# A graph network of four layers on eight cores: order of the moments, splits and trace pieces at the layer boundaries

## Chip, cores and metric

The kernel runs on the 8 NeuronCores of one Trainium2 chip. Each core has its own engines: TensorE (PE in the profile, PEld for its weight loads), VectorE (DVE), ScalarE (ACT), GpSimd (POOL) and SyncE (SP), which here only starts transfers. All cores run the same program on different data and do not exchange anything. The metric is the device time in microseconds of the slowest core.

## The reference

Input x has 16 graphs of 512 nodes with 128 features, and one adjacency matrix of 512 x 512. Four layers follow each other, each in the form below:

```python
h = jnp.maximum(_layernorm(x, axis=-1), 0.0)
x = x + _L0_gnn_ref(h, adj, ...)   # normalized adjacency, two linear maps, batch norm over all graphs
h = jnp.maximum(_layernorm(x, axis=-1), 0.0)
x = x + _L1_gnn_ref(h, adj, ...)   # two graph products, then LSTMs over windows of 1, 2, 3 and 4 nodes
h = jnp.maximum(_layernorm(x, axis=-1), 0.0)
x = x + _L2_gnn_ref(h, adj, ...)   # two graph convolutions
h = jnp.maximum(_layernorm(x, axis=-1), 0.0)
x = x + _L3_gnn_ref(h, adj, adj, ...)   # Chebyshev-like filter, attention with 4 heads, feed-forward
```

The layer norm in front of each layer is `(x - mean) / sqrt(var + 1e-5)` over the 128 features. Layer 3 needs the largest eigenvalue of the adjacency matrix. The kernel gets it by squaring a shifted matrix six times and applying the result to a start vector; at one of the squarings the matrix is scaled by its trace, so that its numbers stay in range.

## The kernel before

**Tiling.** A core owns 2 of the 16 graphs (OWN = 2); layer 0 needs all 16 on every core, since its batch norm runs over all of them, and the later layers work on the two own graphs k = 0 and 1. A graph's 512 nodes are NT = 4 tiles of 128 nodes on the partitions. HALF = 2 tiles are a half of a graph, so (k, half) names four pieces: (0,0), (0,1), (1,0), (1,1).

**Order.** It is written out by hand: every engine has one program of functions (`layer1`, `lstm`, `layer2` and so on), executed strictly in the order in which they are called, and semaphores connect the engines. An instruction that waits holds up everything behind it on its engine. No planner moves anything.

**A layer boundary.** At each of the three boundaries the same chain runs for each half. TensorE has transposed the layer's output into PSUM. VectorE adds it to X (`x_added`), takes the statistics of two tiles (`half_stats`, two instructions), makes mean and variance of them (`half_moments`: two aggregations, then VE and NMEAN, with a wait on the statistics in front and another in the middle). GpSimd raises the variance to -1/2 and multiplies for the bias (`pool_rstd`: lines 380 and 385). ScalarE normalizes two tiles with ReLU (`act_norm_half`, line 416). VectorE splits the result into a high and a low part (`half_split`: lines 1188 and 1190), and TensorE multiplies with the split adjacency matrix (`over_nodes_split`, lines 434 to 436: three matmuls for each of the four tiles). TensorE needs the first half of a graph to start, and the second half from its seventh matmul on. `halves_normed(layer, ln)` writes VectorE's order down for all three boundaries. Graph 0's product comes first, then (in layer 1) a squaring block or (in layer 2) transposes and a product for the eigenvector, then graph 1's product.

**Squaring blocks.** The six squarings are 24 blocks of four matmuls of 512 columns (`pe_block`, line 499; up to block 15 with a fifth small one, line 502), strewn over the program as filler for TensorE. A block goes to one of two PSUM banks and is evicted by ScalarE (`act_block`) or VectorE (`dve_block`). A block whose number is not the first or second of its squaring waits until the block two before it is evicted. Blocks 9 to 13 are in layer 1, 14 to 19 in the LSTM, 20 to 23 in layer 2 (E_LN1, E_LSTM, E_LN2).

**LSTM.** Ten cells (CELLS, n = 0 to 9) run over windows of 1 to 4 nodes, for both graphs in turn; slot 2n + k is cell n of graph k. Per slot TensorE does the input part (`x_part`, line 1604) and the recurrent part (`h_part`, line 1615), ScalarE the gates (line 724) and a tanh (line 730), VectorE the cell state (`cell_state`, lines 1229 to 1234) and the hidden state (`hidden`, line 1242). In the cells 6 to 9 each of these works on 128 columns.

**Trace.** Before blocks 20 to 23 the matrix' trace is taken: `dve_trace` multiplies the four diagonal tiles with the identity and sums along the row (line 539), TensorE sums over partitions with a product of four columns (`pe_norm`, line 518, in the PSUM bank of the odd blocks), then `dve_total`, `dve_inverse` and `dve_scale` give the factor (one column each), with which ScalarE evicts blocks 20 to 23. All of this hangs on cell 8 (TRACE_CELL).

Of the kernel before, what the change touches and what calls it, by code (L numbers as in the profile page):

```python
# [86 lines left out]

E_BN1, E_BN2, E_LN1, E_LSTM, E_LN2 = (0, 5), (5, 9), (9, 14), (14, 20), (20, 24)
NORMED = (5,)
TRACE_CELL = 8  # L90
LSTM_HALVES = [0, 2, 2, 0, 0, 2, 2, 0, 0, 0, 0, 2, 2, 0, 0, 0, 0, 0, 0, 0]
assert sum(LSTM_HALVES) == 2 * (E_LSTM[1] - E_LSTM[0])
BLOCKS_BY_DVE = [E_BN1[0] + 4, E_LN1[0] + NT] + list(range(*E_LSTM))
# [19 lines left out]
def build(nc, d, out):  # L113
    with ExitStack() as ctx:
# [398 lines left out]

        def pe_norm(pe, s):

            pe.wait_ge(e_trace, NORMED.index(s) + 1)
            wait_kept(pe, NT * s)
            t.matmul(bank(EIG[1])[:, 0:NT], ones[:], trace_parts, start=True, stop=True).then_inc(e_sum, 1)

# [13 lines left out]
                if n in BLOCKS_BY_ACT:  # L533
                    act_block(act, n)

        def dve_trace(dve, s):
            wait_kept(dve, NT * s)
            for m in range(NT):
                last = v.scalar_tensor_tensor(trace_rows[:, m, :], eig_src(s)[:, m, m * P:(m + 1) * P].bitcast(F32), 1.0, ident,
                                              ALU.mult, ALU.mult, accum_out=trace_parts[:, m:m + 1])  # L540
            last.then_inc(e_trace, 1)

        def dve_total(dve, s):
            dve.wait_ge(e_sum, NORMED.index(s) + 1)
# [25 lines left out]
        with nc.Block() as block:  # L570
# [38 lines left out]
            def _(act):  # L609
# [82 lines left out]
                    act_block(act, E_BN2[0] + 3)  # L692

                def layer1():
                    act_block(act, E_LN1[0])
                    act_norm_half(act, LN_L1, 0, 0)
                    act_block(act, E_LN1[0] + 1)
                    act_norm_half(act, LN_L1 + 1, 0, 1)
                    act_norm_half(act, LN_L1 + 2, 1, 0)
                    act_norm_half(act, LN_L1 + 3, 1, 1)  # L700
                    for k in range(OWN):
                        act.wait_ge(own_agg, k + 1)
                        a.activation(aggS[:, k, :], bank(3 * k + 1), ACT.Copy).then_inc(own_kept, 1)
                        if k == 0:
                            act_block(act, E_LN1[0] + 2)
                    for k in range(OWN):
                        act.wait_ge(g_w0, k + 1)
                        a.activation(h1H[:, k, :], bank(3 * k + 2), ACT.Relu).then_inc(g_h1h, 1)
                    act_block(act, E_LN1[0] + 3)
                    load_table(ACT.Sigmoid)  # L710
                    for k in range(OWN):
                        act.wait_ge(g_agg1, k + 1)
                        a.activation(aggS[:, k, :], bank(3 * k), ACT.Copy).then_inc(g_kept1, 1)
                    for k in range(OWN):
                        act.wait_ge(g_w1, k + 1)
                        a.activation(HF[:, k, :], bank(3 * k + 1), ACT.Relu).then_inc(hf_ok, 1)
# [245 lines left out]
            def _(dve):  # L962
# [229 lines left out]
                def halves_normed(layer, ln):  # L1192

                    half_stats(dve, ln, 0, 0)
                    x_added(layer, 0, 1)
                    half_moments(dve, ln)
                    half_stats(dve, ln + 1, 0, 1)
                    x_added(layer, 1, 0)
                    half_moments(dve, ln + 1)
                    half_stats(dve, ln + 2, 1, 0)  # L1200
                    x_added(layer, 1, 1)
                    if layer < 2:
                        half_stats(dve, ln + 3, 1, 1)
                    half_split(layer, 0, 0)
                    half_moments(dve, ln + 2)
                    half_split(layer, 0, 1)
                    if layer == 2:
                        half_stats(dve, ln + 3, 1, 1)
                    half_moments(dve, ln + 3)
                    half_split(layer, 1, 0)  # L1210
                    half_split(layer, 1, 1)
# [38 lines left out]
                def lstm():  # L1250
                    for n in range(len(CELLS)):
                        if n:
                            hidden(1, n - 1)
                        lstm_blocks(2 * n)
                        cell_state(0, n)
                        if n == TRACE_CELL:
                            dve_trace(dve, NORMED[0])
                        hidden(0, n)
                        lstm_blocks(2 * n + 1)
                        cell_state(1, n)  # L1260
                        if n == TRACE_CELL:
                            dve_total(dve, NORMED[0])
                            dve_inverse(dve, NORMED[0])
                            dve_scale(dve, NORMED[0])
                    x_added(1, 0, 0)
                    hidden(1, len(CELLS) - 1)
                    halves_normed(1, LN_L2)
# [202 lines left out]
            def _(pe):  # L1470
# [151 lines left out]
                def lstm():  # L1622
                    for n in range(len(CELLS)):
                        for k in range(OWN):
# [2 lines left out]
                            if CELLS[n][1]:  # L1627
                                h_part(k, n)
                            lstm_halves(2 * n + k)
                        if n == TRACE_CELL:  # L1630
                            pe_norm(pe, NORMED[0])
                    for k in range(OWN):
                        pe.wait_ge(l_h[k], len(CELLS))
                        transposes(bank_tiles(RING * k), [LG[:, k, i * P:(i + 1) * P] for i in range(NT)]).then_inc(rows_T, 1)
                        if k == 0:
                            pe_block(pe, E_LN2[0])

                def layer2():
                    pe_blocks(pe, (E_LN2[0] + 1, E_LN2[0] + NT))

                    def hn_T(k):
                        pe.wait_ge(x_ok, 2 * (OWN + k + 1))
# [291 lines left out]
```

## Time and profile before

| | |
|---|---|
| time, median of three runs | 312.35 us |
| time of the profiled execution | 312.29 us |
| its span on the slowest core (core 7) | 310.5 us |
| spans of the other cores | 308.6 to 310.4 us |
| TensorE busy | 293.3 us, 94% |
| VectorE busy | 210.6 us, 68% |
| ScalarE busy | 200.3 us, 65% |
| GpSimd busy | 91.2 us, 29% |

The profile records one execution with the start and duration of each instruction on each engine. The span runs from the first to the last instruction; the execution's time is 1.8 us longer, for what lies around it. Matmuls are pipelined, so neighbouring ones overlap in the timeline, and the same holds for short instructions on VectorE and ScalarE: the distance from start to start is what one costs the queue. A bracket such as `[1.20 <-DVE hnL L1190]` says how long the engine was idle before an instruction and which instruction released it. L with a number is the line of the kernel. The boundaries lie at 127 to 134 us (before layer 1), 202 to 207 us (before layer 2) and 228 to 234 us (before layer 3), the LSTM between 154 and 202 us.

### The profile page before, as it was taken

What the parts mean: (1) busy time and instruction counts of PE and PEld (TensorE: products, weight loads), DVE (VectorE), ACT (ScalarE), POOL (GpSimd) and SP (SyncE); (2) the same over time, 40 slices, a digit from 0 to 9 for tenths busy, and PEclk for the clock granted to TensorE, in tenths of its full rate; (3) what the DMA queues carried; (4) which work ended last, traced back from release to release, by engine and by line L of the source; (5) the groups of instructions that cost most, each with busy time, mean ns of one, the idle gap of its engine ahead of it and who ended that gap; (6) DMA issues with size and microseconds to landing.
All of it is one profiled execution on the core that took longest, in us unless ns stands there. A gap on an engine that the chain in (4) does not pass through costs nothing.

```text
span 310.5 us, 4982 instructions; the slowest of 8 cores (308.6 to 310.5 us)
## 1 busy us (share of the span) xinstructions
PE 293.3 (94%) x1651; PEld 215.4 (69%) x1651; DVE 210.6 (68%) x751; ACT 200.3 (65%) x428; POOL 91.2 (29%) x149
## 2 busy tenths in 40 slices
PE   8899999999998999989999999999989998999991
PEld 7776667667664444668568999867767866787781
DVE  0889976986576876741054656786556878899866
ACT  1667776569448886655375666675235379999850
POOL 0558987563100000320000011040022330285561
PEclk9999999999999999999999999999999999999998
DMA  6799900000000000000000000000000048400001
GB/s 187 184 324 313 342 2 1 1 0 2 0 0 0 0 2 2 0 0 2 0 0 0 2 0 1 2 1 0 2 1 0 2 100 200 109 2 2 1 3 68
DMA packets 4393, 14.43 MB, mean 46 GB/s; under 512 B 656, under 2 KB 1168, under 8 KB 3984
## 3 DMA queue, kind: packets, MB, share of 16 engines
q1 hardware_dynamic: 4368, 14.12, 16.1%
q8 instruction: 13, 0.21, 0.3%
q14 instruction: 12, 0.10, 0.1%
HBM read 10.45 MB, written 0.52 MB: 35 GB/s over the span
## 4 chain that ended last, share of the span: by engine, by line
PE 71%; ACT 12%; DVE 9%; DMA 2%; POOL 2%; issue 2%; POOLq 0%; DVEq 0%; ACTq 0%
PE PS L1544 9%; PE PS L1529 9%; PE PS L434 8%; PE PS L436 8%; PE PS L435 8%; PE PS L1604 8%; ACT SM L822 5%; ACT PT L834 4%; PE PS L499 3%; PE PS L450 3%; PE PS L1615 3%; PE PS L442 3%; DMA front<-in_front 2%; PE PS L1729 1%; PE PS L1474 1%
## 5 line engine op out<-in xcount | busy, mean ns | idle before, releaser
L380 POOL TENSOR_TENSOR AFFINE<-VE,MHALF 128x2 f32<-128x2 f32 (+3 forms) x36 | 32.2, 895 | 92.0 <-DVE NMEAN L372 46.3
L434 PE MATMUL PS<-mats,hnL 128*128 128x512 f32 x88 | 41.1, 467 | 3.2 <-DVE hnL L1190 2.9
L436 PE MATMUL PS<-mats,hnH 128*128 128x512 f32 x88 | 34.6, 393 | 0.0
L435 PE MATMUL PS<-mats,hnH 128*128 128x512 f32 x88 | 34.4, 391 | 0.0
L406 ACT ACTIVATE hn<-XR,AFFINE 128x128 f32<-128x128 f32 x56 | 23.1, 485 | 14.9 <-POOL AFFINE L393 14.8
L724 ACT ACTIVATE GA<-PS,GB 128x128 f32<-128x128 f32 (+3 forms) x72 | 25.6, 425 | 7.9 <-PE PS L1615 4.7
L1529 PE MATMUL PS<-aggS,W 128*128 128x512 f32 x64 | 30.0, 593 | 0.0
L499 PE MATMUL PS<-powers 128*128 128x512 f32 x96 | 28.5, 426 | 0.7 <-ACT powers L529 0.7
L1544 PE MATMUL PS<-hr,W 128*128 128x512 f32 x64 | 27.7, 593 | 0.2 <-ACT hr L682 0.2
L682 ACT ACTIVATE hr<-H,AFF 128x512 f32<-128x512 f32 x32 | 24.2, 805 | 3.1 <-PE PS L1544 2.6
L672 ACT ACTIVATE H<-PS,front 128x512 f32<-128x512 f32 x32 | 20.0, 676 | 8.4 <-PE PS L1529 8.4
L434 PEld LDWEIGHTS PS<-mats,hnL 128*128 128x128 f32 x88 | 16.6, 188 | 10.5 <-DVE hnL L1190 3.8
L1355 DVE CUSTOM_DVE_ANT_0 SM<-PS,adjN,NS 128x512 f32<-128x512 f32 x32 | 22.6, 746 | 1.7 <-PE PS L450 1.0
L822 ACT ACTIVATE SM<-SM,MN 128x512 f32<-128x512 f32 x32 | 22.7, 715 | 0.0
L1544 PEld LDWEIGHTS PS<-hr,W 128*128 128x128 f32 x64 | 12.1, 190 | 15.2 <-issue 12.6
L499 PEld LDWEIGHTS PS<-powers 128*128 128x128 f32 x96 | 17.1, 189 | 6.0 <-issue 1.4
L1084 DVE BATCH_NORM_STATS2 bst<-H 128x6 f32<-128x512 f32 x32 | 20.5, 680 | 0.5 <-ACT H L672 0.4
L435 PEld LDWEIGHTS PS<-mats,hnH 128*128 128x128 f32 x88 | 16.6, 188 | 6.0 <-issue 3.2
L878 POOL TENSOR_TENSOR hnL<-hn,hnH 128x512 fp32r<-128x512 f32 x13 | 16.8, 1291 | 11.2 <-DVE hnH L990 11.2
L436 PEld LDWEIGHTS PS<-mats,hnH 128*128 128x128 f32 x88 | 16.5, 188 | 3.9
L1053 DVE TENSOR_TENSOR aggS<-PS,dinvB 128x512 f32<-128x512 f32 x16 | 10.9, 683 | 11.6 <-PE PS L436 11.1
L450 PE MATMUL PS<-front,SM 128*128 128x128 f32 x128 | 16.9, 275 | 1.9 <-ACT PT L834 1.9
(274 smaller groups left out, 625.9 us busy)
## 6 DMA issues: line engine op xcount, KB each, us to landing
XR<-in_x SPq DMA_DIRECT2D x7, 512.0 KB, 13.0
W<-in_blocks SPq DMA_DIRECT2D x1, 3008.0 KB, 24.5
powers<-qk SPq DMA_DIRECT2D x12, 128.0 KB, 2.4
mats<-qk SPq DMA_DIRECT2D x12, 128.0 KB, 2.4
front<-in_front SPq DMA_DIRECT2D x1, 1112.5 KB, 7.7
adjN<-in_adjN SPq DMA_DIRECT2D x1, 1024.0 KB, 11.9
ROW<-in_rows SPq DMA_DIRECT2D x1, 704.0 KB, 17.0
X<-in_x SPq DMA_DIRECT2D x1, 512.0 KB, 8.6
```

The lines of the kernel that those rows point to most:

```text
L380: g.tensor_tensor(ln_of(RSTD, j), ln_of(VE, j), MHALF[:, 0:LN_TILES[j]], ALU.pow).then_inc(ln_rstd, 1)
L434: t.matmul(ps, low[:, m, :], matH[:, m, :], start=start and m == 0, stop=False)
L435: t.matmul(ps, high[:, m, :], matL[:, m, :], start=False, stop=False)
L436: last = t.matmul(ps, high[:, m, :], matH[:, m, :], start=False, stop=stop and m == NT - 1)
L450: last = t.transpose(ps[:, i, :], x, ident)
L499: last = t.matmul(bank(EIG[n % 2]), eig_src(s)[:, m, r * P:(r + 1) * P], eig_src(s)[:, m, :], start=m == 0, stop=m == NT - 1 and s >= DOUB ...
L682: a.activation(hr[:, i % 2, h, :], H1[:, h, b, :], ACT.Relu, bias=AFF[:, 2 + h:3 + h], scale=AFF[:, h:h + 1]).then_inc(hr_ok, 1)
L724: a.activation(GA[:, k, gate, 0:width], gate_bank(k, n, gate), ACT.Tanh if gate == 2 else ACT.Sigmoid, bias=GB[:, 4 * (p - 1) + gate:4 * ( ...
L822: a.activation(SM[:, q % 3, h, :], SM[:, q % 3, h, :], ACT.Exp, bias=MN[:, q % 3, h:h + 1], scale=-1.0, accum_out=SUM[:, q // 2, n % HEADS ...
L1529: last = t.matmul(bank(2 + 2 * (b % 2) + h), w("L0_W1", h), aggS[:, b % 2, :], start=True, stop=True)
L1544: last = t.matmul(to, w("L0_W2", h), hr[:, i % 2, h, :], start=h == 0, stop=h == 1)
L1604: last = t.matmul(gate_bank(k, n, gate), w("L1_Wih", 4 * (p - 1) + gate), src, start=s == 0 or j == 0, stop=s == 0)
```

## The change

- `halves_normed`: the moments of a half now stand directly behind its statistics, ahead of the addition for the next half. Graph 0's two splits, with the moments of (1,0) between them, now stand ahead of the addition and the statistics of half (1,1). The special order for the third boundary is gone; all three have one order.
- ScalarE's `layer1`: each of the first two normalizations is now ahead of the eviction of a squaring block (9 and 10) instead of behind it.
- Trace: the four multiplications are spread: two in slot 14 (cell 7, graph 0), one in slot 15 (cell 7, graph 1), one in slot 16 (cell 8, graph 0). TensorE's sum of the trace moves from behind cell 8 to between graph 0's and graph 1's part of cell 9; the reduction and the reciprocal go ahead of the hidden state of graph 0 in cell 9, the scale behind it.
- TensorE's block 21 (the second of E_LN2) moves from behind the transposes of graph 1 to ahead of them, directly behind block 20.

No instruction is added or removed.

```diff
--- before.py
+++ after.py
@@ -87,7 +87,7 @@
 
 E_BN1, E_BN2, E_LN1, E_LSTM, E_LN2 = (0, 5), (5, 9), (9, 14), (14, 20), (20, 24)
 NORMED = (5,)
-TRACE_CELL = 8
+TRACE_SLOTS = {14: (0, 1), 15: (2,), 16: (3,)}
 LSTM_HALVES = [0, 2, 2, 0, 0, 2, 2, 0, 0, 0, 0, 2, 2, 0, 0, 0, 0, 0, 0, 0]
 assert sum(LSTM_HALVES) == 2 * (E_LSTM[1] - E_LSTM[0])
 BLOCKS_BY_DVE = [E_BN1[0] + 4, E_LN1[0] + NT] + list(range(*E_LSTM))
@@ -513,7 +513,7 @@
 
         def pe_norm(pe, s):
 
-            pe.wait_ge(e_trace, NORMED.index(s) + 1)
+            pe.wait_ge(e_trace, NT * (NORMED.index(s) + 1))
             wait_kept(pe, NT * s)
             t.matmul(bank(EIG[1])[:, 0:NT], ones[:], trace_parts, start=True, stop=True).then_inc(e_sum, 1)
 
@@ -533,12 +533,12 @@
                 if n in BLOCKS_BY_ACT:
                     act_block(act, n)
 
-        def dve_trace(dve, s):
+        def dve_trace(dve, s, parts):
             wait_kept(dve, NT * s)
-            for m in range(NT):
+            for m in parts:
                 last = v.scalar_tensor_tensor(trace_rows[:, m, :], eig_src(s)[:, m, m * P:(m + 1) * P].bitcast(F32), 1.0, ident,
                                               ALU.mult, ALU.mult, accum_out=trace_parts[:, m:m + 1])
-            last.then_inc(e_trace, 1)
+            last.then_inc(e_trace, len(parts))
 
         def dve_total(dve, s):
             dve.wait_ge(e_sum, NORMED.index(s) + 1)
@@ -692,10 +692,10 @@
                     act_block(act, E_BN2[0] + 3)
 
                 def layer1():
+                    act_norm_half(act, LN_L1, 0, 0)
                     act_block(act, E_LN1[0])
-                    act_norm_half(act, LN_L1, 0, 0)
+                    act_norm_half(act, LN_L1 + 1, 0, 1)
                     act_block(act, E_LN1[0] + 1)
-                    act_norm_half(act, LN_L1 + 1, 0, 1)
                     act_norm_half(act, LN_L1 + 2, 1, 0)
                     act_norm_half(act, LN_L1 + 3, 1, 1)
                     for k in range(OWN):
@@ -1192,20 +1192,17 @@
                 def halves_normed(layer, ln):
 
                     half_stats(dve, ln, 0, 0)
+                    half_moments(dve, ln)
                     x_added(layer, 0, 1)
-                    half_moments(dve, ln)
                     half_stats(dve, ln + 1, 0, 1)
+                    half_moments(dve, ln + 1)
                     x_added(layer, 1, 0)
-                    half_moments(dve, ln + 1)
                     half_stats(dve, ln + 2, 1, 0)
-                    x_added(layer, 1, 1)
-                    if layer < 2:
-                        half_stats(dve, ln + 3, 1, 1)
                     half_split(layer, 0, 0)
                     half_moments(dve, ln + 2)
                     half_split(layer, 0, 1)
-                    if layer == 2:
-                        half_stats(dve, ln + 3, 1, 1)
+                    x_added(layer, 1, 1)
+                    half_stats(dve, ln + 3, 1, 1)
                     half_moments(dve, ln + 3)
                     half_split(layer, 1, 0)
                     half_split(layer, 1, 1)
@@ -1253,15 +1250,18 @@
                             hidden(1, n - 1)
                         lstm_blocks(2 * n)
                         cell_state(0, n)
-                        if n == TRACE_CELL:
-                            dve_trace(dve, NORMED[0])
+                        if 2 * n in TRACE_SLOTS:
+                            dve_trace(dve, NORMED[0], TRACE_SLOTS[2 * n])
+                        if n == len(CELLS) - 1:
+                            dve_total(dve, NORMED[0])
+                            dve_inverse(dve, NORMED[0])
                         hidden(0, n)
+                        if n == len(CELLS) - 1:
+                            dve_scale(dve, NORMED[0])
                         lstm_blocks(2 * n + 1)
                         cell_state(1, n)
-                        if n == TRACE_CELL:
-                            dve_total(dve, NORMED[0])
-                            dve_inverse(dve, NORMED[0])
-                            dve_scale(dve, NORMED[0])
+                        if 2 * n + 1 in TRACE_SLOTS:
+                            dve_trace(dve, NORMED[0], TRACE_SLOTS[2 * n + 1])
                     x_added(1, 0, 0)
                     hidden(1, len(CELLS) - 1)
                     halves_normed(1, LN_L2)
@@ -1627,16 +1627,16 @@
                             if CELLS[n][1]:
                                 h_part(k, n)
                             lstm_halves(2 * n + k)
-                        if n == TRACE_CELL:
-                            pe_norm(pe, NORMED[0])
+                            if k == 0 and n == len(CELLS) - 1:
+                                pe_norm(pe, NORMED[0])
                     for k in range(OWN):
                         pe.wait_ge(l_h[k], len(CELLS))
                         transposes(bank_tiles(RING * k), [LG[:, k, i * P:(i + 1) * P] for i in range(NT)]).then_inc(rows_T, 1)
                         if k == 0:
-                            pe_block(pe, E_LN2[0])
+                            pe_blocks(pe, (E_LN2[0], E_LN2[0] + 2))
 
                 def layer2():
-                    pe_blocks(pe, (E_LN2[0] + 1, E_LN2[0] + NT))
+                    pe_blocks(pe, (E_LN2[0] + 2, E_LN2[0] + NT))
 
                     def hn_T(k):
                         pe.wait_ge(x_ok, 2 * (OWN + k + 1))
```

## Rows read from the trace of the kernel before

**Rows 1.** The page, section 1: busy us (share of the span) xinstructions of each engine.

```profile
PE 293.3 (94%) x1651; PEld 215.4 (69%) x1651; DVE 210.6 (68%) x751; ACT 200.3 (65%) x428; POOL 91.2 (29%) x149
```

**Rows 2.** Chain that ended last, 127 to 134 us: start us, us, what.

```profile
130.98 0.60 ACT powers L529
```

**Rows 3.** Timeline, TensorE, first boundary: start us, us, engine line op, tiles, shapes, count [idle before].

```profile
133.18 0.50 PE L434 MATMUL PS<-mats,hnL 128*128 128x512 f32 x1 [1.20 <-DVE hnL L1190]
...
137.01 0.45 PE L434 MATMUL PS<-mats,hnL 128*128 128x512 f32 x1
...
138.45 0.39 PE L434 MATMUL PS<-mats,hnL 128*128 128x512 f32 x1
```

**Rows 4.** Timeline, TensorE, second boundary.

```profile
206.69 0.50 PE L434 MATMUL PS<-mats,hnL 128*128 128x512 f32 x1 [0.38 <-DVE hnL L1190]
...
210.92 0.39 PE L434 MATMUL PS<-mats,hnL 128*128 128x512 f32 x1
```

**Rows 5.** Timeline, TensorE, third boundary.

```profile
233.07 0.50 PE L434 MATMUL PS<-mats,hnL 128*128 128x512 f32 x1 [1.36 <-DVE hnL L1190]
```

**Rows 6.** Timeline, TensorE, the last steps of the LSTM.

```profile
193.52 1.06 PE L1615 MATMUL PS<-HB,W 128*128 128x128 f32 x8
...
195.31 1.06 PE L1615 MATMUL PS<-HB,W 128*128 128x128 f32 x8
196.61 0.38 PE L518 MATMUL PS<-tiny,ones 128*128 128x4 f32 x2 [0.24 <-DVE Dg L539]
196.85 1.14 PE L1604 MATMUL PS<-XW,W 128*128 128x128 f32 x8
197.82 1.06 PE L1615 MATMUL PS<-HB,W 128*128 128x128 f32 x8
```

**Rows 7.** Timeline, VectorE, the last steps of the LSTM.

```profile
193.62 0.29 DVE L1234 TENSOR_TENSOR CC<-IG,FC 128x128 f32<-128x128 f32 x1
194.29 0.29 DVE L1242 TENSOR_TENSOR HB<-GA,TC 128x128 f32<-128x128 f32 x1 [0.37 <-ACT TC L730]
...
195.62 0.28 DVE L539 SCALAR_TENSOR_TENSOR Dg<-powers,front 128x128 f32<-128x128 f32 x1
...
196.47 0.29 DVE L1242 TENSOR_TENSOR HB<-GA,TC 128x128 f32<-128x128 f32 x1
```

**Rows 8.** Timeline, VectorE, the three boundaries.

```profile
128.23 0.49 DVE L360 BATCH_NORM_STATS2 ST<-X 128x6 f32<-128x128 f32 x2
...
202.40 0.47 DVE L360 BATCH_NORM_STATS2 ST<-X 128x6 f32<-128x128 f32 x2
...
228.57 0.42 DVE L1173 SCALAR_TENSOR_TENSOR X<-PS,X 128x256 f32<-128x256 f32 x1 [5.18 <-PE PS L450]
229.03 0.49 DVE L360 BATCH_NORM_STATS2 ST<-X 128x6 f32<-128x128 f32 x2
229.43 0.41 DVE L1173 SCALAR_TENSOR_TENSOR X<-PS,X 128x256 f32<-128x256 f32 x1
229.75 0.24 DVE L367 BATCH_NORM_AGGREGATE MV<-ST 128x2 f32<-128x6 f32 x2
...
230.17 0.48 DVE L360 BATCH_NORM_STATS2 ST<-X 128x6 f32<-128x128 f32 x2
...
232.26 0.29 DVE L1188 CAST hnH<-hn 128x256 fp32r<-128x256 f32 x1
...
234.24 0.48 DVE L360 BATCH_NORM_STATS2 ST<-X 128x6 f32<-128x128 f32 x2
234.75 0.25 DVE L367 BATCH_NORM_AGGREGATE MV<-ST 128x2 f32<-128x6 f32 x2
```

**Rows 9.** Timelines of GpSimd and ScalarE, third boundary.

```profile
230.34 0.70 POOL L380 TENSOR_TENSOR AFFINE<-VE,MHALF 128x2 f32<-128x2 f32 x1 [21.13 <-DVE NMEAN L372]
...
231.35 0.88 ACT L416 ACTIVATE hn<-X,AFFINE 128x128 f32<-128x128 f32 x2 [2.58 <-POOL AFFINE L385]
```

**Rows 10.** Busy time of each engine by windows (length; PE, PEld, DVE, ACT, POOL busy; granted clock; DMA).

```profile
228.00:234.00 6.00, 4.30 (x33) 3.73 (x32) 4.98 (x26) 2.44 (x5) 2.41 (x5) 1.00 0.01 1
```

## The prediction

> **What bounds the kernel now.** I read the page first. TensorE is busy for 94% of the span [rows 1], so a change that moves only small VectorE and ScalarE work can pay only where TensorE stands still. The chain of waits shows one such place: in front of layer 1 it runs through an eviction of a squaring block at 130.98 [rows 2] and the normalization queued behind it on ScalarE. The timelines of the single engines then give four places and their sizes; the reader should look at the bracket that says how long TensorE was idle and for whom.
>
> First boundary (before layer 1): the product starts at 133.18 after 1.20 us of idleness, waiting for VectorE's low half of hn [rows 3]. Second (before layer 2): 0.38 us, behind squaring blocks that fill the time before it [rows 4]. Third (before layer 3): 1.36 us [rows 5]. Inside the LSTM: two neighbouring recurrent groups start 1.79 us apart (193.52 and 195.31), but the next comes 2.51 us later, at 197.82 [rows 6]. The reason is on VectorE: four multiplications for the trace stand between a cell state and the hidden state, which starts 2.18 us after the one before it (194.29 to 196.47) [rows 7] instead of 1.79; and the product that sums the trace waits for them at the head of TensorE's queue.
>
> **The boundary's queue before and after.** From the start of the first half's statistics to the start of the product the old order took 4.95 us at the first boundary (128.23 to 133.18), 4.29 at the second (202.40 to 206.69) and 4.04 at the third (229.03 to 233.07) [rows 3 to 5, 8]. The new order is the same at all three, so I lay it out by start-to-start distances on VectorE, all from the third boundary [rows 8]: addition to statistics 0.46 (228.57 to 229.03); statistics to an instruction that does not need them 0.40 (to 229.43); aggregation to what follows the moments 0.42 (229.75 to 230.17). Moments directly behind statistics exist once, in the last half: 234.24 to 234.75, 0.51. I take 0.51 and keep 0.40 as the other end. From the start of the split to TensorE it is 0.81 (232.26 to 233.07).
>
> New queue, from the statistics of half (0,0): 0.51 + 0.42 (moments) + 0.46 (addition) + 0.51 + 0.42 + 0.46 (half (0,1), and the addition for (1,0)) + 0.40 (statistics of (1,0)) = 3.18 to graph 0's split, + 0.81 = 3.99 to the product. Is hn there by 3.18? GpSimd's power starts 0.59 after the aggregation, ScalarE 1.01 after that, for 0.88 [rows 8, 9]: 0.51 + 0.59 + 1.01 + 0.88 + 0.02 = 3.01. So VectorE's own queue ends last, by 0.17 us. The old ScalarE order would have spoilt this at the first boundary, where the eviction at 130.98 would stand ahead of a normalization ready at 128.23 + 2.11 = 130.34; the change swaps these two. The eviction then starts near 131.1, which delays nothing, as the block that waits for it is issued only behind the first product.
>
> First boundary: 4.95 - 3.99 = 0.96 us. Second: 4.29 - 3.99 = 0.30. Third: 4.04 - 3.99 = 0.05.
>
> **What is late next.** The statistics of half (1,1) now stand behind graph 0's whole split. From the same origin: hn of (0,1) is there at 0.51 + 0.42 + 0.46 + 0.51 + 0.59 + 1.01 + 0.88 + 0.02 = 4.40; its split takes VectorE less than the 0.81 above, I take 0.70; then 0.46 to the statistics and 0.51 to the aggregation, 6.07; 0.59, 1.01, 0.90 to the split of (1,1), 8.57; 0.81 until TensorE may use it, 9.38. TensorE wants it in the middle of graph 1's product. At the first boundary that is 3.99 + 3.83 (graph 0's product and a block, 133.18 to 137.01) + 1.44 (six matmuls, to 138.45) = 9.26 [rows 3]: a stall of 0.12. At the second the transposes and the eigenvector product lie between (206.69 to 210.92, 4.23) [rows 4]: 3.99 + 4.23 + 1.44 = 9.66, 0.28 to spare. Behind the waiting split on VectorE stand the eigenvector's columns, which TensorE wants only behind graph 1's product. So the first boundary gives 0.96 - 0.12 = 0.84.
>
> **The trace.** Removed at the old place: 2.51 - 1.79 = 0.72 us [rows 6]. A multiplication costs 0.21 of VectorE (195.62 to 196.47 for four) [rows 7]. Between a cell state's last instruction and the hidden state lie 0.67 us (193.62 to 194.29), most of it a wait for ScalarE's tanh, whose own instruction before it takes another 0.21. Slot 14 gets two multiplications (0.42) and just fits, slots 15 and 16 get one. So ScalarE's tanh hides them; without that cover they would cost up to the old 0.72 together. The product that sums them moves behind graph 0's part of the last step and is no longer waited for, but it keeps its own time on a full TensorE: 196.61 to 196.85, 0.24 [rows 6] (bounds: nothing, if it slips into the pipeline, and 0.38, its whole length). Reduction and reciprocal go into the shadow of the last tanh of graph 0, the scale behind its last hidden state, where VectorE waits for gates; no row prices them there, and as operations on one column I put them below a multiplication each, 0 to 0.42 together, and take 0. Net gain 0.72 - 0.24 = 0.48, since graph 1's last step is the one delayed.
>
> **The squaring block moved ahead of graph 1's last transposes.** It delays these transposes by a few tenths at most, as they wait for graph 1's last hidden state in any case; the addition that reads them comes 2.3 us after the first statistics (0.51 + 0.42 + 0.46 + 0.51 + 0.42) and does not notice. ScalarE evicts the moved block before the first normalization is ready, so hn no longer stands behind it. The blocks now end earlier than VectorE is ready, so TensorE idles for about 1 us there instead of 0.38: the move makes the 0.30 above possible and is worth nothing more.
>
> **Sum.** 0.84 + 0.48 + 0.30 + 0.05 = 1.67 us. The profiled execution took 312.29 us (its span is 310.5) and the median is 312.35, so the two agree: 312.29 - 1.67 = 310.6. After the third boundary every wait is on another engine, none on a load with a start of its own, so the shift arrives at the end.
>
> The Trainium skill has a rule that gives another size: "VectorE: DVE Perf Modes", section "The DRAIN you can't avoid", says that a VectorE operation in any case starts only when the pipeline is empty and that a semaphore between two of them costs nothing extra. By it moments behind statistics would start after 0.40, too. The trace disagrees in the one place that shows it, 0.51 against 0.40 [rows 8].
>
> **Rivals.** (a) *The wait between statistics and moments is free.* For it: one pair of rows is thin evidence. The queue would be 3.77 and the last half 0.33 earlier (9.05 against 9.04 wanted, no stall): 1.18 + 0.48 + 0.52 + 0.27 = 2.45 us, time 309.8. (b) *Graph 1's last half comes 0.5 us later than laid out*, through slower GpSimd powers and ScalarE's evictions in between. It costs 0.50 at the first boundary and 0.22 at the second: 0.95 of gain left, 311.3. For it: the room is 0.3 us or less. Against: each step is a row of this trace. (c) *The trace gives back what it saved*, since the reduction and the reciprocal delay a hidden state: 0.48 lost, 311.1. Against: the shadow above. (d) *The gain does not reach the end*, the change does nothing: 312.3. (e) *The clock falls*, slower than before. TensorE's idleness at the second boundary grows from 0.38 to about 1 us. If the granted clock fell from 2.4 to 1.2 GHz there, the next product (2 x 1.44 = 2.88 us) would take up to twice as long: 310.6 + 2.9 = 313.5. It decides the sign once 1.67 us are lost, three fifths of that product. Against it: 1.36 us of idleness at the third boundary leave the clock at 1.00 [rows 5, 10].
>
> **How the numbers follow.** Forecast 310.6: 0.62, with its own range 310.2 to 311.0 (0 to 0.38 for the summing product, 0.1 us either way per boundary). (a) 0.10, (b) 0.12, (c) 0.08, (d) 0.05, (e) 0.03. The range takes in (a) to (c) and leaves out (d) and (e): 309.7 to 311.6. 2% of the time is 6.2 us, about what a measurement of this kernel can tell from no change; no case reaches it, (e) with more products at the lower clock comes closest. Faster by over 2%: 0.01; within: 0.97; slower: 0.02.
>
> **What would show it.** In the profile after: 3.99 us from statistics to product at each boundary, with 0.51 between statistics and aggregation; recurrent groups 1.79 apart throughout, with one gap of 0.24 ahead of graph 1's last step; a hidden state 0.67 behind its cell state in slots 14 to 16; a wait of about 0.1 in the middle of graph 1's product in layer 1 and none in layer 2. The prediction is wrong if TensorE stands longer in those products, if hn ends after VectorE is ready for it, or if the granted clock leaves 1.00 between 200 and 240 us.

## The result

The changed kernel takes 310.81 us, the kernel before 312.35 (medians of six runs each). The ratio is 0.9955, with a 95% interval of 0.9943 to 0.9966: 1.1 to 1.8 us faster, and within 2%. The forecast was 310.6 us. The profiled execution took 310.93 us, against 312.29 before. A few executions ran slow on the cores of one half of the chip (one of these six of the kernel before, 334.82 us, and later one of the changed kernel, 1655 us), and the ratios are made of the others.

The page of the profile after, its first line and the busy times (as [rows 1]):

```profile
span 309.1 us, 4984 instructions; the slowest of 8 cores (307.9 to 309.1 us)
...
PE 294.0 (95%) x1651; PEld 216.7 (70%) x1651; DVE 211.6 (68%) x751; ACT 200.5 (65%) x428; POOL 91.0 (29%) x149
```

TensorE executes the same number of instructions in a span that is 1.4 us shorter; the time in which it is idle fell from 17.2 to 15.1 us.

TensorE's timeline at the first boundary, after (columns as in [rows 3], to which it answers):

```profile
132.33 0.50 PE L434 MATMUL PS<-mats,hnL 128*128 128x512 f32 x1 [0.28 <-DVE hnL L1190]
...
136.18 0.45 PE L434 MATMUL PS<-mats,hnL 128*128 128x512 f32 x1
...
137.40 0.39 PE L436 MATMUL PS<-mats,hnH 128*128 128x512 f32 x1
137.81 0.50 PE L434 MATMUL PS<-mats,hnL 128*128 128x512 f32 x1
138.14 0.39 PE L435 MATMUL PS<-mats,hnH 128*128 128x512 f32 x1
...
139.39 0.66 PE L1567 MATMUL PS<-bias_rows,sum_rows 3*128 3x128 f32 x4
```

Graph 0's product starts at 132.33 with 0.28 us of idleness in front instead of 1.20. Then look at graph 1's product: its seventh matmul should follow 137.40 by 0.23 us, as 137.40 follows 137.17, but starts at 137.81, takes 0.50 instead of 0.39 and is followed only after 0.33 by the next one. From the start of graph 1's product (136.18) to the bias rows (139.39) pass 3.21 us; before it was 2.91, from 137.01 in [rows 3] to the same bias product, which the timeline of the kernel before has at 139.92:

```profile
139.92 0.66 PE L1567 MATMUL PS<-bias_rows,sum_rows 3*128 3x128 f32 x4
```

VectorE's timeline there, after (as the first boundary in [rows 8]):

```profile
128.34 0.49 DVE L360 BATCH_NORM_STATS2 ST<-X 128x6 f32<-128x128 f32 x2
128.86 0.25 DVE L367 BATCH_NORM_AGGREGATE MV<-ST 128x2 f32<-128x6 f32 x2
...
131.54 0.28 DVE L1188 CAST hnH<-hn 128x256 fp32r<-128x256 f32 x1
...
137.33 0.42 DVE L1190 TENSOR_TENSOR hnL<-hn,hnH 128x256 fp32r<-128x256 f32 x1
```

Statistics at 128.34, aggregation 0.52 later, the split at 131.54 (3.20 later), the product at 132.33 (3.99). The last line is the low half that the seventh matmul waited for: it ends at 137.75.

TensorE after, in the last steps of the LSTM and at the starts of the products of layer 2 and 3 (as [rows 6, 4, 5]):

```profile
194.79 1.06 PE L1615 MATMUL PS<-HB,W 128*128 128x128 f32 x8
...
196.58 1.06 PE L1615 MATMUL PS<-HB,W 128*128 128x128 f32 x8
197.47 0.28 PE L518 MATMUL PS<-tiny,ones 128*128 128x4 f32 x2
197.62 1.14 PE L1604 MATMUL PS<-XW,W 128*128 128x128 f32 x8
198.59 1.06 PE L1615 MATMUL PS<-HB,W 128*128 128x128 f32 x8
...
205.35 0.50 PE L434 MATMUL PS<-mats,hnL 128*128 128x512 f32 x1 [0.97 <-DVE hnL L1190]
...
231.73 0.50 PE L434 MATMUL PS<-mats,hnL 128*128 128x512 f32 x1 [1.31 <-DVE hnL L1190]
```

The recurrent groups are 1.79 us apart where 2.51 stood before; the trace's product at 197.47 starts without a wait and pushes the input part behind it by 0.15, and graph 1's recurrent group comes 2.01 after graph 0's. VectorE's first statistics at the second and third boundary, after (as in [rows 8]):

```profile
201.38 0.46 DVE L360 BATCH_NORM_STATS2 ST<-X 128x6 f32<-128x128 f32 x2
...
227.74 0.49 DVE L360 BATCH_NORM_STATS2 ST<-X 128x6 f32<-128x128 f32 x2
```

In the last step of graph 0 reduction and reciprocal stand between cell state and hidden state, which are 0.67 us apart as in the steps without them:

```profile
197.89 0.29 DVE L1228 TENSOR_TENSOR IG<-GA 128x128 f32<-128x128 f32 x1 [0.24 <-ACT GA L724]
198.15 0.29 DVE L1230 TENSOR_TENSOR FC<-GA,CC 128x128 f32<-128x128 f32 x1
198.47 0.29 DVE L1231 TENSOR_TENSOR CC<-IG,FC 128x128 f32<-128x128 f32 x1
198.68 0.15 DVE L545 TENSOR_REDUCE tiny<-PS 128x1 f32<-128x4 f32 x1
198.87 0.16 DVE L549 RECIPROCAL tiny<-tiny 128x1 f32<-128x1 f32 x1
199.14 0.39 DVE L1239 TENSOR_TENSOR LG<-GA,TC 128x128 f32<-128x128 f32 x1
```

From here on a boundary's queue is the time from its first statistics to the start of its product. The second and the third are 205.35 - 201.38 = 3.97 and 231.73 - 227.74 = 3.99 us, against 4.29 and 4.04 before. The windows around both, after (as [rows 10]: length, busy times, granted clock):

```profile
200.00:205.40 5.40, 4.43 (x24) 3.35 (x22) 5.08 (x25) 3.61 (x11) 1.83 (x4) 1.00 0.00 0
227.00:232.00 5.00, 3.35 (x27) 2.97 (x26) 4.42 (x23) 2.05 (x5) 1.82 (x4) 1.00 0.01 2
```

TensorE is idle for 0.97 us in front of the second product and for 1.31 us in front of the third, and the granted clock is 1.00 in both windows, the full 2.4 GHz.

Added up in distances, which do not depend on where a span begins:

| stretch | before | after | gain | forecast |
|---|---|---|---|---|
| statistics to product, layer 1 | 4.95 | 3.99 | 0.96 | 0.96 |
| that product to the bias rows behind graph 1's | 6.74 | 7.06 | -0.32 | -0.12 |
| graph 1's recurrent group of cell 8 (195.31; after 194.79) to the statistics of the second boundary | 7.09 | 6.59 | 0.50 | 0.48 |
| statistics to product, layer 2 | 4.29 | 3.97 | 0.32 | 0.30 |
| statistics to product, layer 3 | 4.04 | 3.99 | 0.05 | 0.05 |

That is 1.51 us; the stretches in between are the same within 0.05 each. These rows are of the slowest core of each profile, but the other cores agree: the first queue is 3.99 to 4.00 us on all eight cores (4.92 to 4.95 before), the second 3.96 to 3.98 (4.29 to 4.30), the third 3.99 to 4.00 (4.03 to 4.04). From the first statistics of the first boundary to those of the second pass 73.01 to 73.05 us (74.13 to 74.20 before), and from there to those of the third 26.31 to 26.36 (26.63 to 26.66). Behind the third boundary the cores of one execution differ by up to 0.6 us, in both kernels.

### The profile page after: what moved, and what is told of

Read it like the earlier page. It is cut to its first block, busy times and chain, and to the rows that moved or that the text cites. A ratio compares the mean times of both kernels' runs of the same rounds, so it can differ in the third digit from the quotient of the medians.

```text
span 309.1 us, 4984 instructions; the slowest of 8 cores (307.9 to 309.1 us)
## 1 busy us (share of the span) xinstructions
PE 294.0 (95%) x1651; PEld 216.7 (70%) x1651; DVE 211.6 (68%) x751; ACT 200.5 (65%) x428; POOL 91.0 (29%) x149
## 4 chain that ended last, share of the span: by engine, by line
PE 73%; ACT 10%; DVE 10%; DMA 3%; issue 1%; POOL 1%; POOLq 0%; DVEq 0%; ACTq 0%
PE PS L1544 9%; PE PS L1529 9%; PE PS L1604 9%; PE PS L434 8%; PE PS L436 8%; PE PS L435 8%; ACT SM L822 5%; PE PS L1615 4%; ACT PT L834 4%; PE PS L450 3%; PE PS L499 3%; PE PS L442 3%; DMA front<-in_front 3%; DVE ST L360 1%; PE PS L1729 1%
```

## The experiments

Each kernel is the changed one or the one before with the edit shown. The chip and the hour shift the kernel before between 312.05 and 314.88 us, so I compare ratios to the kernel before on the same chip (the changed kernel: 0.9955), and read the mechanism from distances in the profiles.

### The parts one by one

**Boundaries only.** The kernel before with the new `halves_normed` and ScalarE's new order in `layer1`; trace and block 21 as before.

> The kernel before with the new order of the boundaries on VectorE and ScalarE only; trace and squaring block 21 stay where they were. Theory (terms add, and the block stands in front of graph 0's normalization at the second boundary): first boundary gains 0.64 (0.96 less the 0.30 that the profile after shows inside graph 1's product), third 0.05, but the second nothing, since ScalarE evicts block 21 ahead of the first normalization, as in the profile before, and hn comes 0.3 us later than VectorE could use it. Sum 0.7 us, time 311.65. Rival (the block is not in the way): the second boundary gains its 0.30 here as well, 311.35.

Measured: 0.998 (0.9971 to 0.9989), 311.47 us against 312.05. From the first statistics to the bias rows of layer 1 it takes 11.05 us (before 11.69), the second queue 4.30, the third 4.00. The theory holds, and the rival falls: without the moved block the second boundary gains nothing.

**Trace only.** The kernel before with the new trace part.

> The kernel before with the trace part only (pieces spread, product moved to the last step). Theory: recurrent groups 1.79 us apart, one gap of 0.22 before graph 1's last step, statistics of the second boundary 0.50 earlier than before, all else unchanged: 311.85. Rival (the trace gives back what it saved, because the squaring blocks behind it set the second boundary): no gain, 312.35.

Measured: 0.9982 (0.9973 to 0.9990), 311.52 against 312.05 us. The statistics of the second boundary come 6.58 us after graph 1's recurrent group of cell 8, where 7.09 stood before; the second queue stays at 4.30. The time is 0.53 us lower, so that the 0.5 us arrive at the end.

**Block 21 back.** The changed kernel with

```diff
-                            pe_blocks(pe, (E_LN2[0], E_LN2[0] + 2))
+                            pe_block(pe, E_LN2[0])
...
-                    pe_blocks(pe, (E_LN2[0] + 2, E_LN2[0] + NT))
+                    pe_blocks(pe, (E_LN2[0] + 1, E_LN2[0] + NT))
```

> The changed kernel with block 21 back behind graph 1's transposes. Theory: hn of the first half ends about 0.3 us later at the second boundary, its queue goes from 3.97 to about 4.27 us, time 0.3 above the changed kernel, 311.1. Rival (the move is worth nothing by itself): same as the changed kernel, 310.8.

Measured: 0.9963 (0.9950 to 0.9976). The time alone can't tell it from the changed kernel; the profile can: the second queue is 4.29 us, not 3.97, and from the first statistics of the second boundary to those of the third it takes 26.62 to 26.64 us on all eight cores, not 26.31 to 26.36. So the 0.3 us are still there at the end of layer 2. ScalarE's and VectorE's timelines in this kernel:

```profile
203.28 0.19 ACT L526 ACTIVATION_READ_ACCUMULATOR powers<-PS,tiny 128x1 f32 x1
203.37 1.80 ACT L416 ACTIVATE hn<-X,AFFINE 128x128 f32<-128x128 f32 x4
...
204.27 0.29 DVE L1188 CAST hnH<-hn 128x256 fp32r<-128x256 f32 x1 [0.22 <-ACT hn L416]
```

The reading of block 21's row sums is directly in front of the normalization (203.37), which had its factors ready at 202.86, and VectorE stands still for 0.22 us before the split. The three parts add up: 0.20% and 0.18% from the first two, and with 0.1% for the 0.32 us of this one 0.48%, against 0.45% for the whole.

**ScalarE's old order in layer 1.** The changed kernel with

```diff
-                    act_norm_half(act, LN_L1, 0, 0)
                     act_block(act, E_LN1[0])
-                    act_norm_half(act, LN_L1 + 1, 0, 1)
+                    act_norm_half(act, LN_L1, 0, 0)
                     act_block(act, E_LN1[0] + 1)
+                    act_norm_half(act, LN_L1 + 1, 0, 1)
```

> The changed kernel with ScalarE's old order in layer 1 (evictions of blocks 9 and 10 ahead of the normalizations). Theory: the first normalization starts behind the eviction, 1.1 us later, graph 0's product about 0.9 us later, so that nearly the whole gain of the first boundary is gone; the wait inside graph 1's product stays at 0.1 to 0.3: time 0.6 to 0.9 above the changed kernel, 311.4 to 311.7. Rival (VectorE's order alone brings the gain, the swap is free either way): same as the changed kernel, 310.8.

Measured: 0.9984 (0.9975 to 0.9993), 0.9 us above the changed kernel. TensorE in this kernel, where the first statistics start at 127.89:

```profile
132.84 0.51 PE L434 MATMUL PS<-mats,hnL 128*128 128x512 f32 x1 [1.20 <-DVE hnL L1190]
```

The first queue is back at 4.95 us with 1.20 us of idleness, and graph 1's product still has its gap, so the stretch from the first statistics to the bias rows (at 139.82) is 11.93 us: longer than before the change (11.69). Without the swap VectorE's new order costs 0.24 us in layer 1. The swap without the new order was not run; in the kernel before VectorE stood still for ScalarE only 0.30 us ahead of its first split, so by that row it would have brought 0.3 us at most.

### What was lost inside graph 1's product

**The changed kernel again**, as the base for the next three. On this chip both kernels were slower by 2.5 to 2.8 us (last section).

> The changed kernel once more, beside the next three on the same chip: ratio to the kernel before 0.9955 as at first, 1.4 us faster. In the profile statistics to product 3.99, 3.97 and 3.99 us at the three boundaries, and 0.3 us lost inside graph 1's product in layer 1.

Measured: 0.9963 (0.9950 to 0.9976). Queues of 3.99, 3.97 and 3.99 us, graph 1's product to the bias rows 3.20.

**The addition first.** The changed kernel with

```diff
                     half_moments(dve, ln + 2)
-                    half_split(layer, 0, 1)
                     x_added(layer, 1, 1)
+                    half_split(layer, 0, 1)
                     half_stats(dve, ln + 3, 1, 1)
```

> The changed kernel, but the addition for half (1,1) stands ahead of the split of half (0,1) on VectorE, at all boundaries. VectorE stands still 0.2 us there for hn, and the addition fills that. Theory (the 0.3 us inside graph 1's product in layer 1 are a wait for half (1,1), whose chain starts too late): its statistics start 0.3 us earlier, its low half is there 0.15 us before TensorE wants it, the product runs without a gap (2.91 instead of 3.21 us), time 0.3 us below the changed kernel. Half (0,1) becomes ready at about the moment when TensorE wants it, so a new wait of up to 0.1 is possible in graph 0's product. Rival (that loss is made up by the waits behind it, ScalarE's evictions of layer 1 being the real bound): the gap goes and the time stays.

Measured: 0.9960 (0.9947 to 0.9973), 313.54 against 313.65 us. TensorE's timeline around the seventh matmul of graph 1's product in this kernel:

```profile
136.63 0.40 PE L436 MATMUL PS<-mats,hnH 128*128 128x512 f32 x1
136.86 0.43 PE L434 MATMUL PS<-mats,hnL 128*128 128x512 f32 x1
137.13 0.40 PE L435 MATMUL PS<-mats,hnH 128*128 128x512 f32 x1
...
138.38 0.66 PE L1567 MATMUL PS<-bias_rows,sum_rows 3*128 3x128 f32 x4
```

The gap is gone (136.86 follows 136.63 by 0.23), and from the start of graph 1's product (135.42) to the bias rows it is 2.96 instead of 3.20 us. What stayed is a few hundredths behind the seventh matmul (0.27 to its successor), where the data come just in time. From the first statistics to the bias rows it is 10.82 instead of 11.04: 0.22 us, of 0.3 expected. The time moves the same way by 0.1 us, which these runs cannot resolve. How far the 0.22 get can be read on cores 2 and 3, whose clock stayed at 1.00 in this profile: there the first statistics of the second boundary come 72.83 and 72.82 us after those of the first, against 73.01 to 73.05 in the changed kernel's first profile. The gain is still there behind the LSTM.

**Bias rows first.** The changed kernel with graph 0's four bias products ahead of graph 1's product in `layer1`; `bias_rows_of(k)` stands for the loop over the four products of graph k, whose lines are left out here:

```diff
...
+                    pe.wait_ge(rank1_ok, 1)
+                    bias_rows_of(0)
                     over_nodes_split(bank(4), hnH[:, 1], hnL[:, 1], pe=pe, parts=2).then_inc(own_agg, 1)
-                    pe.wait_ge(rank1_ok, 1)
                     for k in range(OWN):
...
+                        if k:
+                            bias_rows_of(k)
```

> The changed kernel, but TensorE does the four small products with the bias rows of graph 0 in layer 1 (0.59 us) ahead of graph 1's product instead of behind it. Theory: TensorE then wants half (1,1) 0.6 us later, later than it is ready; the gap of 0.3 us goes, time 0.3 us below the changed kernel. Rival as for the kernel beside it: the time stays.

Measured: 0.9951 (0.9937 to 0.9965), 313.20 against 313.65 us. TensorE in this kernel, the sixth and the seventh matmul of graph 1's product:

```profile
137.40 0.39 PE L436 MATMUL PS<-mats,hnH 128*128 128x512 f32 x1
137.62 0.39 PE L434 MATMUL PS<-mats,hnL 128*128 128x512 f32 x1
```

Graph 1's seventh matmul no longer waits, and the linear map behind both comes 11.40 us after the first statistics, 11.63 in the changed kernel: again 0.23. Both edits take the wait away by different means, one by an earlier half, one by a later want, and give the same.

### What the trace cost

**All four pieces in slot 14.** `TRACE_SLOTS = {14: (0, 1, 2, 3)}`.

> The changed kernel, but all four trace multiplications stand in slot 14; the product stays at the last step. This takes the cover of ScalarE's tanh away: the hidden state of that slot starts 0.4 us later than without them, as at the old place. Theory as in the prediction (without the cover they cost up to 0.72 us again): a recurrent group comes later than 1.79 us, time up to 0.7 above the changed kernel. Rival (only the product that waited at the head of TensorE's queue cost time; TensorE needs a hidden state 0.4 us or more after it is there): groups stay 1.79 apart, time that of the changed kernel.

Measured: 0.9965 (0.9952 to 0.9978), the changed kernel beside it 0.9963. VectorE in this kernel, the cell state's last instruction and the hidden state behind the pieces, then TensorE's recurrent group of graph 1 in cell 7 and that of graph 0 in cell 8, which reads the hidden state:

```profile
193.39 0.29 DVE L1231 TENSOR_TENSOR CC<-IG,FC 128x128 f32<-128x128 f32 x1
...
194.44 0.28 DVE L1239 TENSOR_TENSOR HB<-GA,TC 128x128 f32<-128x128 f32 x1
```

```profile
193.28 1.06 PE L1615 MATMUL PS<-HB,W 128*128 128x128 f32 x8
...
195.07 1.06 PE L1615 MATMUL PS<-HB,W 128*128 128x128 f32 x8
```

The hidden state starts 1.05 us behind its cell state instead of 0.67 and ends at 194.72. TensorE begins the group that reads it at 195.07, 1.79 us after the one before, as if nothing had happened. The prediction's price for the missing cover, up to 0.72, is refuted: it is nothing.

**The changed kernel a third time**, as the base for the next three; only its time is used.

> The changed kernel a third time, beside the next three on the same chip: ratio to the kernel before 0.9955 to 0.9965.

Measured: 0.9950 (0.9936 to 0.9964).

**Spread only.** The changed kernel with `pe_norm` behind cell 8 again, and `dve_total`, `dve_inverse` and `dve_scale` behind graph 1's cell state of cell 8; the pieces stay in slots 14 to 16.

> The changed kernel, but the product that sums the trace, the reduction, the reciprocal and the scale are back at their old places (behind cell 8); the four multiplications stay spread over slots 14 to 16. Theory (what cost time was the product waiting at the head of TensorE's queue): the multiplications are done before TensorE comes to it, it costs 0.22 us there as at the new place, time that of the changed kernel. Rival (the move is needed): part of the old 0.72 us is back, time 0.3 to 0.5 above it.

Measured: 0.9949 (0.9936 to 0.9962). TensorE at the old place of the product:

```profile
194.35 1.06 PE L1614 MATMUL PS<-HB,W 128*128 128x128 f32 x8
195.24 0.28 PE L518 MATMUL PS<-tiny,ones 128*128 128x4 f32 x2
195.38 1.14 PE L1603 MATMUL PS<-XW,W 128*128 128x128 f32 x8
196.36 1.06 PE L1614 MATMUL PS<-HB,W 128*128 128x128 f32 x8
```

The product starts 0.89 us behind the group, without a wait, and pushes the input part by 0.15; the group behind comes 2.01 us after, as in the changed kernel.

**Move only.** `TRACE_SLOTS = {16: (0, 1, 2, 3)}`: the pieces at their old place, the product in the last step.

> The changed kernel, but the four multiplications are together at their old place (slot 16); the product stays in the last step. Theory: graph 0's hidden state of cell 8 comes 0.4 us later, but TensorE needs it 0.3 to 0.7 us after that, and the product finds the pieces done: groups 1.79 us apart where the clock is full, time that of the changed kernel; spreading the pieces is worth nothing by itself. Rival (the prediction's reading, the pieces delay the recurrent group): time 0.4 us above it.

Measured: 0.9951 (0.9938 to 0.9964). VectorE's cell state and hidden state around the four pieces, and TensorE's groups:

```profile
194.37 0.29 DVE L1231 TENSOR_TENSOR CC<-IG,FC 128x128 f32<-128x128 f32 x1
...
195.43 0.29 DVE L1239 TENSOR_TENSOR HB<-GA,TC 128x128 f32<-128x128 f32 x1
```

```profile
194.27 1.06 PE L1615 MATMUL PS<-HB,W 128*128 128x128 f32 x8
...
196.06 1.06 PE L1615 MATMUL PS<-HB,W 128*128 128x128 f32 x8
```

The hidden state is as late as in the kernel before (1.06 us behind the cell state), and the groups are 1.79 us apart. So each half of the trace change alone gives the whole gain, and the other half then adds nothing (the statistics of the second boundary come 6.58 to 6.59 us after graph 1's group of cell 8 in both kernels and in the changed one): what cost time was that the product came to the head of TensorE's queue before the pieces were done.

### A version with both moves

**The addition first, and in layer 3 the first split ahead of the statistics of (1,0):**

```diff
                     x_added(layer, 1, 0)
-                    half_stats(dve, ln + 2, 1, 0)
+                    if layer < 2:
+                        half_stats(dve, ln + 2, 1, 0)
                     half_split(layer, 0, 0)
+                    if layer == 2:
+                        half_stats(dve, ln + 2, 1, 0)
                     half_moments(dve, ln + 2)
-                    half_split(layer, 0, 1)
                     x_added(layer, 1, 1)
+                    half_split(layer, 0, 1)
```

> The changed kernel with two more moves on VectorE: the addition for half (1,1) ahead of the split of half (0,1) at all boundaries, and at the third boundary graph 0's first split ahead of the statistics of half (1,0). Theory: the first gives 0.22 us as in the earlier run; the second starts the third product as soon as hn is there, 3.82 instead of 3.99 us after the first statistics, 0.17 us. Time 0.4 us below the changed kernel, ratio to it 0.9988. Rival (the later statistics of graph 1's halves make TensorE wait in graph 1's product of layer 3): the third queue shortens and the time stays at 0.2 below.

Measured: 0.9946 (0.9931 to 0.9960), 310.39 us against 310.62 for the changed kernel and 312.14 for the one before: the lowest median of its chip, though its difference to the changed kernel is smaller than the intervals. The expectation was 0.4 us below the changed kernel, and half of that came. The first part is there in full: from the first statistics of the first boundary to those of the second it takes 72.78 to 72.81 us on all eight cores, 0.22 less than in the changed kernel. The third queue is 3.84 us. TensorE there:

```profile
230.69 0.50 PE L434 MATMUL PS<-mats,hnL 128*128 128x512 f32 x1 [1.17 <-DVE hnL L1190]
...
232.19 0.60 PE L450 MATMUL PS<-front,hn 128*128 128x128 f32 x4
232.63 0.51 PE L434 MATMUL PS<-mats,hnL 128*128 128x512 f32 x1
232.97 0.40 PE L435 MATMUL PS<-mats,hnH 128*128 128x512 f32 x1
...
234.23 0.50 PE L1719 MATMUL PS<-bias_rows,minus_rows 2*128 2x512 f32 x1
```

Most of the 0.15 us of the third queue is given back at once: the seventh matmul of the product (232.63) starts 0.44 behind the transposes, where it was 0.36 in the changed kernel, and its successor follows after 0.34, not 0.32; over the whole product (to the rank-one product at 234.23) 3.54 us instead of 3.42. Of 0.15 us gained 0.12 went, inside graph 0's product and not in graph 1's, where the expectation had looked. The 0.22 and the 0.03 left make 0.25 us, and the median is 0.23 lower.

## Why the prediction was right, and where it was not

*The queue of the boundary.* 3.18 to the split and 3.99 to the product were forecast, 3.20 and 3.99 measured in layer 1, 3.97 and 3.99 for the product in the others. Moments directly behind their statistics start after 0.50 to 0.53 us in all nine pairs, not 0.40, so rival (a) falls, and with it for this stretch the rule of the Trainium skill, "VectorE: DVE Perf Modes", section "The DRAIN you can't avoid", that a semaphore between two operations costs nothing extra: each of these pairs paid 0.12 us here. The 0.40 is measured with another kind of instruction behind the statistics, so the 0.12 alone could also lie in the kind. But the cell state shows the same sign between instructions of one shape: FC, which does not need IG, starts 0.26 us behind it (197.89 to 198.15), and CC, which needs both, 0.32 behind FC (to 198.47).

*ScalarE's swap* was read rightly as a condition of the first boundary's gain: the changed kernel without it stands 0.9 us higher.

*What is late next: the mis-sized term.* The stall in graph 1's product was put at 0.12 us, and it was 0.30. Two parts: the half was ready at 9.47 us after the first statistics (forecast 9.38) and wanted at 9.29 (9.26), so that TensorE waited 0.18; and the first matmul behind a wait starts its successor after 0.33 instead of 0.23 us, 0.10 to 0.11 more, which the sum did not have. At the head of graph 0's product the same price had been paid before and after and cancelled (0.34 and 0.35 us to the second matmul); in the middle of one it is new. With the block in between the stretch lost 0.32 us where 0.12 were forecast. These 0.20 us less, against 0.04 more in the queue of layer 2 and in the trace, lead from 1.67 forecast to the 1.51 of the distances; the medians say 1.54. In layer 2 there was room, as forecast, and no gap.

*The trace: right size, wrong reason.* Forecast 0.48, measured 0.50, with 0.22 left for the product (0.24). The prediction named two causes of the old 0.72 us, the product waiting on TensorE and the four multiplications delaying the hidden state, and it gave the multiplications a price of up to 0.72 unless ScalarE's tanh covers them. The runs with all four in slot 14 or 16 show that 0.34 to 0.35 us are left between even the late hidden state and the group that reads it, and that only the product at the head of TensorE's queue cost time. The prediction's own rows held a hint: the hidden state came 0.39 us late (2.18 instead of 1.79) and the group 0.72. The product could have started 0.89 us behind the group of 195.31, at 196.20, and started at 196.61; these 0.41 us of waiting, and 0.1 us which a product that waited costs beyond one that did not, are the 0.50. That the size came out right is luck: the change took away both causes, so either reading gives the same sum. Rival (c) falls: reduction and reciprocal fitted into the shadow (198.47 to 199.14, 0.67 as without them).

*The moved block.* It was held to be worth nothing beyond the 0.30 it makes possible; measured 0.32 with it and nothing without it, in both runs that have the new order on VectorE and leave the block at its old place. The move without the new order was not run.

*The other rivals.* (b) came in part: the last half was 0.1 and not 0.5 us later than laid out. (d) and (e) did not happen: the distances sum to 1.51 us and the medians differ by 1.54, and the granted clock stayed at 1.00 through 0.97 us of idleness.

## What to carry to other kernels

When a queue is reordered to bring one result forward, follow the result that was pushed back to the instruction that wants it, and add a restart of the consumer (here 0.1 us) to the bare lateness: a wait in the middle of a stream costs more than one that was there anyway. A small instruction that waits at the head of a full engine's in-order queue costs its whole wait (0.41 us here, for a product of 0.24), however cheap the work is that it waits for; test the placement of the waiter and of the work one at a time, as either may be enough. And an order that pays on one engine can need its partner on another: without ScalarE's swap the same VectorE order was a loss in layer 1.

## What the runs showed of the hardware

On one of the chips the kernel before took 314.88 us and the changed one 313.65, 2.5 and 2.8 us more than at first. The windows of the changed kernel there, inside the LSTM (length, busy times, granted clock):

```profile
194.00:196.00 2.00, 2.00 (x20) 2.00 (x19) 1.43 (x7) 1.57 (x8) 0.00 (x0) 1.00 0.00 0
198.00:200.00 2.00, 2.00 (x17) 2.00 (x17) 1.03 (x4) 1.33 (x6) 0.00 (x0) 0.81 0.00 0
200.00:202.00 2.00, 2.00 (x17) 2.00 (x17) 1.49 (x7) 1.07 (x4) 0.00 (x0) 0.81 0.00 0
```

The granted clock stood at 0.81, between its two levels of 1.2 and 2.4 GHz, in stretches of the LSTM on every core, though not in the same ones: from 198 to 202 us on cores 4 to 7, from 170 to 178 us on cores 0 and 1, from 186 to 198 us on cores 2 and 3, each counted from the start of the core's own span. On the core shown the recurrent groups behind the first of these windows stand 2.02 us apart instead of 1.79, and 2.40 instead of 2.01 with the trace's product between them. On the chip of the first comparison all eight cores show 1.00 from 158 to 214 us. TensorE was busy without a gap in the window in front, with the clock still at 1.00. The Trainium skill names such a third state, 13/16, as a limit on the peak current of a die ("TensorE: Matmul & The Clock Gate", section "Seeing it yourself"); 0.81 agrees with it here, but one chip of those used showed it and the others not, and nothing in these runs tells why.

The ratio between the two kernels there (0.9963) is nearly that of the other chips (0.9955 and 0.9950).
